# First expert stage: the down product in three F32R passes, with weights split in pieces through staging places

**Profiler page.** The page is one execution under the profiler, slowest core; times in us unless marked ns, Lnnn a source line. Parts: engine busy times, 40 slices in busy tenths (PEclk is TensorE's granted clock), DMA queues, the critical chain, the costliest instruction groups (busy, mean ns, idle before and its releaser), DMA issues. The chain is left out here.

```text
span 2735.9 us, 37062 instructions
## 1 busy us (share of the span) xinstructions
PE 2378.3 (87%) x11745; PEld 1591.5 (58%) x11746; DVE 1368.9 (50%) x2585; ACT 805.9 (29%) x1530; POOL 1015.9 (37%) x1311
## 2 busy tenths in 40 slices
PE   6999999997799995999999689898648876888886
PEld 4566666664577774444444556666436553666664
DVE  5666666655543432222223397887946662222222
ACT  4545454552332321111112223232133330111110
POOL 1211212111112122455555354654317775444443
PEclk9999999998899998999999899999868886999998
DMA  3000000000555444555555201100034432899995
GB/s 108 1 32 31 31 31 15 15 16 32 151 109 79 115 63 126 115 89 89 91 90 83 65 31 47 38 31 31 16 132 116 131 116 84 221 252 247 252 258 113
DMA packets 137781, 252.77 MB, mean 92 GB/s; under 512 B 34464, under 2 KB 44064, under 8 KB 137696
## 3 DMA queue, kind: packets, MB, share of 16 engines
q1 hardware_dynamic: 79712, 120.94, 16.3%
q0 software_dynamic: 35584, 64.69, 12.9%
q10 hardware_dynamic: 22400, 66.07, 8.0%
HBM read 167.66 MB, written 83.98 MB: 92 GB/s over the span
## 5 line engine op out<-in xcount | busy, mean ns | idle before, releaser
L1314 PE MATMUL c_up<-w,c_xgT 128*128 x576 | 273.7, 598 | 1.6 <-ACT c_xgT L1341 1.6
L414 ACT ACTIVATE a_w<-a_sc,a_shift 128x256 f32<-128x256 f32 (+3 forms) x512 | 229.1, 534 | 147.3 <-PE a_sc L327 143.7
L257 POOL TENSOR_TENSOR a_carrier<-a_shift 128x1 f32<-128x1 f32 x128 | 42.1, 329 | 520.9 <-ACT a_w L414 520.9
L2129 POOL DMA_INDIRECT table<-e_token_now,e_slot_now x192 | 190.3, 991 | 58.7 <-issue 58.7
L1665 PE MATMUL d_qkv_p<-wq_h,d_xnT_h 128*128 128x512 f32 x368 | 162.2, 441 | 15.8 <-POOL d_xnT_l L1607 15.8
L1314 PEld LDWEIGHTS c_up<-w,c_xgT 128*128 128x128 f32 x576 | 104.6, 192 | 107.4 <-issue 107.4
L1687 PE MATMUL d_op<-d_wo,d_aoT 128*128 128x512 f32 x256 | 123.4, 627 | 30.8 <-ACT d_aoT L1755 30.8
L1666 PE MATMUL d_qkv_p<-wq_l,d_xnT_h 128*128 128x512 f32 x368 | 148.4, 403 | 0.0
L1667 PE MATMUL d_qkv_p<-wq_h,d_xnT_l 128*128 128x512 f32 x368 | 148.4, 403 | 0.0
L1299 PE MATMUL c_yp<-w,c_hT 128*128 x288 | 137.1, 599 | 5.3 <-DMA w<-in_w_down_dram 4.2
L1237 POOL TENSOR_TENSOR c_carrier<-ident 128x1 f32<-128x1 f32 x144 | 69.3, 481 | 191.8 <-DMA x<-c_y,c_ids 94.8
(11 more groups left out here) (340 smaller groups left out, 5896.3 us busy)
## 6 DMA issues: line engine op xcount, KB each, us to landing
wg_ring<-in_w_gate_dram ACTq DMA_DIRECT2D x56, 384.0 KB, 4.0
wu_ring<-in_w_up_dram ACTq DMA_DIRECT2D x56, 384.0 KB, 5.3
wd_ring<-in_w_down_dram ACTq DMA_DIRECT2D x56, 384.0 KB, 6.7
x<-a_xt SPq DMA_DIRECT2D x8, 1024.0 KB, 4.3
b_xt<-x SPq DMA_DIRECT2D x8, 1024.0 KB, 5.6
rows<-b_xn SPq DMA_DIRECT2D x8, 1024.0 KB, 5.5
x<-b_xt SPq DMA_DIRECT2D x8, 1024.0 KB, 12.4
d_xt<-x SPq DMA_DIRECT2D x32, 256.0 KB, 2.8
```

Source lines behind the costliest of these rows:

```text
L414: nc.scalar.activation(w[:, s % W_RING, r, P * kc:SEQ], sc[:, r, P * kc:SEQ], ACT.Relu, bias=shift[:], scale=ATTN_SCALE).then_inc(sc_taken, 1)
L1314: ins = pe.matmul(up[:, p, :], xgT[:, p, P * c:P * (c + 1)], w13[:, bass.ds(e * CC + c, 1), :].rearrange("p a f -> p (a f)"), start=(c == ...
L2129: nc.gpsimd.indirect_dma_start(table, bass.IndirectOffsetOnAxis(ap=slot_now[:, at, i, k:k + 1], axis=0), token_now[:, at, i:i + 1], None, ...
```

**Timings so far.**

| what | value |
|---|---|
| time, median of 3 runs | 2752.59 us (2743.83 to 2754.16) |
| profiled execution: its time, its span | 2737.68 us, 2735.9 us |
| matmuls of the stage, first start to last start (`c_up` first, `c_yp` last) | 1077.6 to 1506.3 us |
| TensorE busy in 1120 to 1450 us; granted clock | 330.00 of 330.00 us; 1.00 |
| `c_up` matmul records; `c_yp` matmul records | 576, busy 273.7 us; 288, busy 137.1 us |
| the add into `x2`: issue to landing, min/median/max, 72 adds | 4.7/4.9/6.3 us |
| GpSimd in 1120 to 1450 us: waits of `c_carrier` ended by the add's DMA; by `c_y` | 94.8 us, 45 times; 26.1 us, 12 times |
| ScalarE's copy of x of tile 1 (`c_xgT`): start, duration | 1084.38 us, 0.59 us |
| issue of the loads of `w_down` (8 of 512 KB) begins | 1078.21 us |
| one 128x512 piece of `wq_h` on ScalarE (two take 1.14 us) | 0.57 us |
| one 128x512 piece of `wq_l` on VectorE (two take 1.28 us) | 0.64 us |
| a load of 256 KB (`d_xt`): issue to landing, median of 32 | 2.8 us |
| last add into `x2` issued | 1511.48 us |

**Reference program.**

```python
x1 = silu(einsum('td,ehd->teh', xf, w_gate))       # C = 512, H = 256, 8 experts
x3 = einsum('td,ehd->teh', xf, w_up)
expert_out = einsum('teh,edh->ted', x1 * x3, w_down)
routed = einsum('te,ted->td', comb, expert_out)    # comb: softmax weights of the two best
...
qkv = einsum('lne,fe->lnf', x, weight_qkv)         # the second attention's first product
```

**Modification.** The down product is made of three F32R passes: `hT_h` by `w2_h`, `hT_h` by `w2_l`, `hT_l` by `w2_h`. ScalarE now copies `hT_h` from PSUM, and VectorE subtracts to get `hT_l`. The down weights come in 16 pieces of 128x512 through five places (three of a new buffer `stage`, two of `y`); in tile 0 ScalarE copies each to `w2_h` and VectorE subtracts to `w2_l`, and the first down product waits for all 16. The second attention's weights are no longer loaded whole near the start: 12 pieces come through the three places of `stage` in the last turn, in an uneven spread over its tiles. `h` shares `sil`'s memory. Cut to its core:

```diff
+STAGES = 3
+W2_STAGES = 5
+PIECES_OF = [(), (), (0, 1), (2,), (), (3, 4, 5), (6, 7, 8), (9, 10, 11)]
...
         sil = sb("c_sil", [P, 2, H1])
-        h = sb("c_h", [P, 2, H1])
-        hT = sb("c_hT", [P, 2, HC1 * P])
+        h = sil
+        hT_h, hT_l = (sb(f"c_hT_{n}", [P, 2, HC1 * P], F32R) for n in "hl")
+        w2_h, w2_l = (sb(f"c_w2_{n}", [P, HC1 * E1, C], F32R) for n in "hl")
+        stage = sb("c_stage", [P, STAGES, C])
...
+        W2_PIECES = E1 * HC1
+        def w2_stage(n):
+            k = n % W2_STAGES
+            return stage[:, k, :] if k < STAGES else y[:, k - STAGES, :]
...
         def _(sp):
...
-            for e in range(E1):
-                sp.dma_start(w2[:, HC1 * e:HC1 * (e + 1), :],
-                             w_down[e].rearrange("(c p) o -> p c o", p=P)).then_inc(w2_loaded, 16)
-            sp.dma_start(w_p[:], w_qkv.rearrange("(c p) o -> p c o", p=P)).then_inc(qkv_loaded, 16)
-            with sp.Fori(1, TURNS1) as t:
+            for n in range(W2_PIECES):
+                if n >= W2_STAGES:
+                    sp.wait_ge(w2_split, n - W2_STAGES + 1)
+                e, f = divmod(n, HC1)
+                sp.dma_start(w2_stage(n), w_down[e][P * f:P * (f + 1), :]).then_inc(w2_staged[n % W2_STAGES], 16)
+            with sp.Fori(1, TURNS1 - 1) as t:
                 for r in range(UNROLL1):
                     load_ids(t, r)
+            sp.wait_ge(w2_split, W2_PIECES)
+            def stage_piece(n):
+                if n >= STAGES:
+                    sp.wait_ge(qkv_split, n - STAGES + 1)
+                c, j = QKV_PIECES[n]
+                sp.dma_start(stage[:, n % STAGES, :], w_qkv[P * c:P * (c + 1), C * j:C * (j + 1)])\
+                    .then_inc(staged[n % STAGES], 16)
+            for n in range(STAGES):
+                stage_piece(n)
+            for r in range(UNROLL1):
+                load_ids(TURNS1 - 1, r)
+            for n in range(STAGES, len(QKV_PIECES)):
+                stage_piece(n)
...
             def down(t, r, e):
...
-                    ins = pe.matmul(yp[:, p, :], hT[:, p, P * f:P * (f + 1)],
-                                    w2[:, bass.ds(e * HC1 + f, 1), :].rearrange("p a c -> p (a c)"),
-                                    start=(f == 0), stop=(f == HC1 - 1))
+                    cols = slice(P * f, P * (f + 1))
+                    high, low = (w[:, bass.ds(e * HC1 + f, 1), :].rearrange("p a c -> p (a c)") for w in (w2_h, w2_l))
+                    pe.matmul(yp[:, p, :], hT_h[:, p, cols], high, start=(f == 0), stop=False)
+                    pe.matmul(yp[:, p, :], hT_h[:, p, cols], low, start=False, stop=False)
+                    ins = pe.matmul(yp[:, p, :], hT_l[:, p, cols], high, start=False, stop=(f == HC1 - 1))
...
-                        pe.wait_ge(w2_loaded, 16 * E1)
+                        pe.wait_ge(w2_split, W2_PIECES)
...
         def _(act):
...
+            def take_h(t, r):
+                n, p = number(t, r), r % 2
+                act.wait_ge(h_turned, n + 1)
+                if least(t, r, 2):
+                    act.wait_ge(y_full, n - 1)
+                nc.scalar.copy(hT_h[:, p, :], hp[:, p, 0:HC1 * P]).then_inc(hT_high, 1)
+
             def tile(t, r):
                 n, p = number(t, r), r % 2
+                if least(t, r, 1):
+                    take_h(*later(t, r, -1))
                 act.wait_ge(up_full, n + 1)
...
                     take_x(*after)
-                for c, cols in pieces(t, r):
-                    act.wait_ge(qkv_loaded, 16)
-                    nc.scalar.copy(wq_h[:, c, cols], w_p[:, c, cols]).then_inc(qkv_high, 1)
+                if not least(t, r, 1):
+                    for k in range(W2_PIECES):
+                        act.wait_ge(w2_staged[k % W2_STAGES], 16 * (k // W2_STAGES + 1))
+                        nc.scalar.copy(w2_h[:, k, :], w2_stage(k)).then_inc(w2_high, 1)
+                for k, c, j in pieces(t, r):
+                    act.wait_ge(staged[k % STAGES], 16 * (k // STAGES + 1))
+                    nc.scalar.copy(wq_h[:, c, C * j:C * (j + 1)], stage[:, k % STAGES, :]).then_inc(qkv_high, 1)
...
         def _(dve):
...
             def take_h(t, r):
                 n, p = number(t, r), r % 2
-                dve.wait_ge(h_turned, n + 1)
-                if least(t, r, 2):
-                    dve.wait_ge(y_full, n - 1)
-                dve.tensor_copy(hT[:, p, :], hp[:, p, 0:HC1 * P]).then_inc(hT_ready, 1)
+                dve.wait_ge(hT_high, n + 1)
+                dve.tensor_tensor(hT_l[:, p, :], hp[:, p, 0:HC1 * P], hT_h[:, p, :].bitcast(F32), ALU.subtract)\
+                    .then_inc(hT_ready, 1)
...
+                if not least(t, r, 1):
+                    for k in range(W2_PIECES):
+                        dve.wait_ge(w2_high, k + 1)
+                        dve.tensor_tensor(w2_l[:, k, :], w2_stage(k), w2_h[:, k, :].bitcast(F32), ALU.subtract)\
+                            .then_inc(w2_split, 1)
...
-                w2 = sb("w2", [P, HC1 * E1, C])
...
-                w_p = weights.enter_context(nc.sbuf_tensor("w_p", [P, CC, 3 * C], F32, side="right"))
```

More of the change, by code:

```diff
@@ L1140, with first_ffn_experts @@
 QKV_PIECES = [(c, j) for j in range(3) for c in range(CC)]
-def first_ffn_experts(nc, ident, w13, w13_loaded, w2, w_down, xs, table, x2, tile_expert, tile_slot, w_qkv, w_p,
-                      qkv_loaded, wq_h, wq_l, qkv_high, qkv_split):
+STAGES = 3
+W2_STAGES = 5
+PIECES_OF = [(), (), (0, 1), (2,), (), (3, 4, 5), (6, 7, 8), (9, 10, 11)]
+def first_ffn_experts(nc, ident, w13, w13_loaded, w_down, xs, table, x2, tile_expert, tile_slot, w_qkv,
+                      staged, wq_h, wq_l, qkv_high, qkv_split):
     with ExitStack() as ctx:
@@ L1164, in first_ffn_experts @@
         hp = ps("c_hp", [P, 2, 512])
-        w2_loaded = sem("c_w2_loaded")
+        w2_staged = [sem(f"c_w2_staged{k}") for k in range(W2_STAGES)]
+        w2_high = sem("c_w2_high")
+        w2_split = sem("c_w2_split")
+        hT_high = sem("c_hT_high")
         ids_loaded = [sem(f"c_ids_loaded{r}") for r in range(UNROLL1)]
@@ L1207, in pieces @@
             last = isinstance(t, int) and t == TURNS1 - 1
-            return [(c, slice(C * j, C * (j + 1))) for c, j in QKV_PIECES[2 * r:2 * r + 2]] if last else []
+            return [(n, *QKV_PIECES[n]) for n in PIECES_OF[r]] if last else []
+        W2_PIECES = E1 * HC1
+        def w2_stage(n):
+            k = n % W2_STAGES
+            return stage[:, k, :] if k < STAGES else y[:, k - STAGES, :]
         block = ctx.enter_context(nc.Block())
@@ L1341, in take_x @@
                 nc.scalar.copy(xgT[:, p, :], xp[:, p, :]).then_inc(xgT_ready, 1)
+            def take_h(t, r):
[4 more added lines that the diff above has]
+                nc.scalar.copy(hT_h[:, p, :], hp[:, p, 0:HC1 * P]).then_inc(hT_high, 1)
             def tile(t, r):
                 n, p = number(t, r), r % 2
+                if least(t, r, 1):
+                    take_h(*later(t, r, -1))
                 act.wait_ge(up_full, n + 1)
                 if least(t, r, 2):
-                    act.wait_ge(h_ready, n - 1)
+                    act.wait_ge(h_turned, n - 1)
                 nc.scalar.activation(sil[:, p, :], up[:, p, 0:H1], ACT.Silu).then_inc(sil_ready, 1)
@@ L1351, in tile @@
                     take_x(*after)
-                for c, cols in pieces(t, r):
-                    act.wait_ge(qkv_loaded, 16)
-                    nc.scalar.copy(wq_h[:, c, cols], w_p[:, c, cols]).then_inc(qkv_high, 1)
+                if not least(t, r, 1):
[5 more added lines that the diff above has]
+                    nc.scalar.copy(wq_h[:, c, C * j:C * (j + 1)], stage[:, k % STAGES, :]).then_inc(qkv_high, 1)
             take_x(0, 0)
             turns(act, tile)
+            take_h(TURNS1 - 1, UNROLL1 - 1)
         @block.vector
@@ L1381, in tile @@
                 dve.wait_ge(sil_ready, n + 1)
-                if least(t, r, 2):
-                    dve.wait_ge(h_turned, n - 1)
                 dve.tensor_tensor(h[:, p, :], sil[:, p, :], up[:, p, H1:2 * H1], ALU.mult).then_inc(h_ready, 1)
@@ L1386, in tile @@
                     take_y(*before)
-                for c, cols in pieces(t, r):
-                    dve.wait_ge(qkv_high, QKV_PIECES.index((c, cols.start // C)) + 1)
-                    dve.tensor_tensor(wq_l[:, c, cols], w_p[:, c, cols], wq_h[:, c, cols].bitcast(F32), ALU.subtract)\
+                if not least(t, r, 1):
[3 more added lines that the diff above has]
+                            .then_inc(w2_split, 1)
+                for k, c, j in pieces(t, r):
+                    cols = slice(C * j, C * (j + 1))
+                    dve.wait_ge(qkv_high, k + 1)
+                    dve.tensor_tensor(wq_l[:, c, cols], stage[:, k % STAGES, :], wq_h[:, c, cols].bitcast(F32), ALU.subtract)\
                         .then_inc(qkv_split, 1)
@@ L2778, in program @@
         with ExitStack() as routed:
```

(12 more changed lines are left out.)

**Predicted.** TensorE was taken to bound the stage at 5.81 us a tile, the chain of adds nearly as long. 7 us lost at the start minus 10.5 gained made about 3.5 us less: 2749 us, range 2738 to 2760 us.

**Outcome.** Change in run time: +0.44%.

| | before | after |
|---|---|---|
| time, median of 12 runs each | 2744.62 us (2738.27 to 2754.16) | 2756.61 us (2750.73 to 2764.04) |
| ratio after / before, 95% interval | | 1.0044 [1.0031, 1.0057] |
| first up product of the stage (start in the span) | 1077.57 us | 1076.05 us |
| from there to the issue of the first add | 20.73 us | 27.04 us |
| issue of add 0 to issue of add 64 | 373.12 us | 370.99 us |

The kernel became slower by 12 us (0.44%), and the stage's own clock shows nearly all of it: 11.2 us more from the first up product to the last add, made of 6.3 at the start, 2.1 gained over 64 tiles, and 7.0 lost in the last seven. The second attention's first step follows at the same distance behind the last add in both (12.4 us). The two traced executions differ by more, 17.5 us: behind the last add the one took 1224.4 us and the other 1232.2.

What follows compares the result with a forecast made beforehand.

Steps and rivals of the forecast that it cites:

- 7 us lost at the start: Start of the stage: ScalarE begins the 16 pieces near 1085 us, so the first down product starts near 1100.4 us, 7 us late.
- 10.5 us gained over the tiles: All tiles of the stage: 6.7 us in the loop, 2.5 us in the first turn, perhaps 1.5 us in the last.
- hide behind the waiting adds: Last turn: the second attention's weight pieces were to be covered by the time the adds spend waiting.
- 1.5 us of gain there: Last turn: the forecast said this turn may give 1.5 us.
- its rivals: Adds give nothing in the loop, staged loads land late, clock falls: 2768 us; adds no limit: 2738 us. No separate chances.
- the gain of the adds' chain: Loop's 56 tiles: the adds, 5.69 us a tile, stop the gain at about 0.12 us each, 6.7 us.
- One pair of neighbouring adds: Adds into x2: one lands 5.0 us after issue, the next is issued 0.69 us later: 5.69 us a tile.
- GpSimd's early issue: First turn: GpSimd issues sooner after its wait, so 8 tiles gain 0.31 us each, 2.5 us.
- The clock did fall in the longer wait: Part of the strongest contrary case, 2768 us: TensorE's clock falls in the longer wait. Slower by over 0.5%: chance 0.14.

**Why the prediction was wrong.**

The forecast was 3.5 us less (2749 us from 2752.6), with 7 us lost at the start and 10.5 us gained over the tiles; the kernel became 12 us slower, 1.0044 [1.0031, 1.0057]. In the stage the forecast and the measurement are 14.9 us apart: 8.5 of them stand in the last turn, the last seven adds, and 7.1 in the tiles before, while the start came out 0.7 us better. That 2756.6 us lies inside the stated range of 2738 to 2760 us is luck: the range was laid around 2752.6 us, the kernel before took 2744.6 us over 12 runs, and 12 us on top of 2752.6 would have been outside.

**The main cause of the outcome, and the step that failed: the last turn.** The forecast let the pieces of the second attention's weights hide behind the waiting adds, and even counted 1.5 us of gain there; none of its rivals had the loads slow the adds. The last seven adds took 47.1 us in place of 40.1. The pieces are loaded by DMA while the adds are in flight, and the adds are the chain that ends the stage. The two also lock in step: an add's landing releases VectorE's `c_y`; behind `c_y` VectorE subtracts the pieces that have come; the subtraction frees the places; and the next loads go out just as the next add does. With three loads behind it an add landed 7.5 to 7.7 us after its issue; the same two adds landed after 5.4 to 5.5 us with these loads left out. (Of that, 0.5 us is a slower issue beside VectorE's subtraction: an add with neither landed after 5.0 us.) With nine of the twelve loads left out, and every cast and subtraction left in place, the seven adds took 40.6 us and the kernel fell from 1.0044 to 1.0011 [0.9994, 1.0029] of before. With all loads kept, but nobody waiting for their data, they took 46.1 us in the one execution that was traced: it is the traffic, not the engines' waiting for it.

**Right in kind, too large: the gain of the tiles.** The forecast said that TensorE's tile would fall from 5.81 to 5.50 us, but that the adds, each of which waits for the one before it, would stop the gain near 5.69 us. Both limits were right: with the adds cut to 64 rows and nine of the late loads left out the tiles came 5.48 us apart and the whole kernel took 0.9916 [0.9887, 0.9946] of before; with TensorE alone made quicker (one expert for all tiles, 5.47 us) 64 tiles gained next to nothing (369.8 against 370.3 us without it, in the traces). The term that was mis-sized is the gain of the adds' chain, 6.7 us for the loop's 56 tiles, and 1.5 measured. One pair of neighbouring adds was taken for all. In the kernel after the loop's adds below 6 us are 5.72 us apart on average, and four pauses are longer (6.62 to 6.95 us). The kernel before had three such pauses (6.71 to 7.14 us), but there TensorE was the slower chain, and the adds made the pauses good behind it. Once the adds are the limit, each pause counts in full: 4 times about 1.1 us. Two of the four are late landings (6.1 and 6.2 us); the other two are issues that came 1.4 and 1.8 us behind the end of their wait instead of 0.5, at the same two adds as in the kernel before. What makes either is open.

The first eight tiles gave 0.6 us, not 2.5. The forecast built there on GpSimd's early issue, but it issues 0.34 us behind its wait only for the first four adds, and 0.69 us from the fifth on, before the change as after. TensorE also left 0.24 to 0.44 us ahead of the up products there; with one expert for all tiles that gap was gone, and the eight distances took 45.7 us in place of 46.0, so it held back little.

**Right: the start.** Forecast 7 us, measured 6.3: ScalarE starts the pieces late (1083.5 us), and five places with a round of load, copy and subtraction take until 1098.4 us. The clock did fall in the longer wait, as the forecast feared: TensorE stood idle from 1088.1 to 1098.95 us, the granted clock was 0.50 (1.2 GHz) from 1094 to 1102 us, and the passes there came 0.43 us apart in place of 0.23. It made the start no later than forecast: from the first down product to the first add it took 4.1 us, and 4.6 before. Whether the 6.3 us are a loss of the whole kernel is less sure. With the start loaded whole, on top of the nine loads left out, the medians of ten executions fell from 2751.75 to 2745.79 us; but in the one trace of each the first add came 5.9 us earlier, and the tiles behind it took 5.7 us more.

So the change bought time on an engine that had 0.1 us a tile to give, and paid for it with DMA traffic at a place where the chain of adds could not take it, and most likely with the late weights too.

**What to carry to other kernels.**

Before you speed up the engine that is always busy, find the next chain and take its mean over many rounds, pauses included: in this stage it stood 0.1 us behind, so that 0.31 us a tile became 2 us in all. A chain of DMAs, each of which waits for the last one's landing, paid here for every load of 256 KB issued beside it. So look for a place for such loads where no chain of landings ends the stage, and don't let the chain's own landing be what releases them.

**What the runs showed of the hardware.**

- An add of 128 rows landed 4.9 us after its issue (median), of 64 rows 3.7 us, so half the rows took three quarters of the time.
- An add's issue on GpSimd took 2.10 us in place of 1.60 beside VectorE's subtraction of two SBUF operands in four of five cases of the kernel after (a subtraction at 1493.44 us, an issue of 2.10 us at 1493.49 us). The Trainium skill, "SBUF — State Buffer", section "SBUF: two separate sides", says that VectorE and GpSimd share a port pair which the one that starts first locks for its whole instruction, and that a VectorE instruction with two SBUF inputs takes part in this only against a GpSimd one that reads SBUF. The four slow issues agree; the fifth does not (a subtraction at 1510.17 us, an issue of 1.55 us at 1510.18 us), and beside a subtraction from PSUM (1487.71 us) the issue took 1.60 us.
- An F32R pass of 512 columns follows another by 0.23 us; the first one behind F32 transposes takes 0.32 us to the next (1111.71 to 1112.03). With expert numbers loaded into TensorE's registers the up product often stood 0.3 to 0.6 us behind the pass before it where the adds held TensorE back, and 0.23 us in most tiles where shorter adds let it run; with one expert for all tiles it was 0.23 us in both. The loop's turn cost about 0.6 us with expert numbers in registers (distances near 6.1 us with adds of 64 rows) and nothing without.
